# FFN weights cast to bf16 in DRAM ahead of use, in a fused attention and FFN block on eight cores

## What was changed

After the two bias loads, which are issued when Q is done, GpSimd's queue is given 64 DMAs from the f32 array of the FFN's weights (wf_l) to a new internal DRAM array of bf16 (wfd), one for each tile, with the cast in the DMA. The ring's tiles 64 to 127 are loaded from wfd; before the first of them GpSimd waits for all 64 casts. The Wo tiles are loaded as before.

```diff
+SEMS += ["wf_c", "xs_in0", "xs_in1", "xs_in2", "x1_st0", "x1_st1", "o_st0", "o_st1"]
...
+    t["wfd"] = nc.dram_tensor("wfd", [64, 128, 2048], BF16, kind="Internal").ap()
...
     gpsimd_bias(g, t, s, m, 0)
     gpsimd_bias(g, t, s, m, 1)
+    for n in range(64):
+        g.dma_start(out=t["wfd"][n], in_=t["wf_l"][n]).then_inc(m["wf_c"], 16)
     g.wait_ge(m["tr_mm"], 32)
     g.dma_start(out=s["GA"], in_=t["ga_l"].rearrange("p (a b) -> p a b", b=68)).then_inc(m["ga_in"], 16)
     for n in range(16, 128):
...
 def gpsimd_weights(g, t, s, m, n):
-    g.dma_start(out=s[f"ring{n % NR}"],
-                in_=t["wo_l" if n < 64 else "wf_l"][n % 64].rearrange("p (a b) -> p a b", b=512)
+    if n == 64:
+        g.wait_ge(m["wf_c"], 16 * 64)
+    src = t["wo_l"][n] if n < 64 else t["wfd"][n - 64]
+    g.dma_start(out=s[f"ring{n % NR}"], in_=src.rearrange("p (a b) -> p a b", b=512)
                 ).then_inc(m[f"wt_in{n % NR}"], 16)
```

More of the change, by code:

```diff
@@ L99 @@
 SEMS += ["c_st0", "c_st1"] + [f"y_in{k}{p}" for k in range(2) for p in range(4)]
-SEMS += ["xs_in0", "xs_in1", "xs_in2", "x1_st0", "x1_st1", "o_st0", "o_st1"]
+SEMS += ["wf_c", "xs_in0", "xs_in1", "xs_in2", "x1_st0", "x1_st1", "o_st0", "o_st1"]
 SEMS += ["agg", "root", "norm", "add", "bn2", "agg2", "root2", "norm2", "xn", "xtr", "xcp",
```

## What the kernel has to compute

```python
# x: [2, 4096, 4096]; Wq, Wo, W: [4096, 4096]; 32 query heads, 4 kv heads of 128
def attn(x):
    Q = (x @ Wq.T + bq)          # 8 groups x 4 heads
    K, V = x @ Wk.T + bk, x @ Wv.T + bv
    p = softmax(Q @ K^T / sqrt(128))
    return (p @ V) @ Wo.T + bo
def ffn(h):                      # LoRA-routed linear layer
    out = h @ W.T + b
    probs = softmax(h @ gate_w.T + gate_b)      # 4 ranks (8, 16, 32, 64), top 1
    return out + (h @ A[:r].T @ B[:, :r].T for the rank r chosen per token)
x = x + layernorm(attn(layernorm(x)))
x = x + layernorm(ffn(layernorm(x)))
```

## The kernel as it stood

| what | value |
|---|---|
| median of 3 runs | 3319.66 us (3312.64 to 3374.5) |
| the profiled execution's own time | 3320.92 us |
| its span, slowest core (core 6) | 3319.3 us |
| spans of the eight cores | 3295.6 to 3319.3 us |
| granted TensorE clock, mean | 0.966 to 0.970 |
| PE matmul busy | 3034.5 us, 91% |
| ACT, DVE, POOL busy | 1438.1, 695.2, 155.9 us |
| q0, the queue of GpSimd's DMAs | 144.26 MB, 28.0% of 16 engines |
| q1, the queue of SyncE's DMAs | 134.34 MB, 12.8% of 16 engines |
| HBM read, written | 355.69 MB, 67.11 MB |

### Its profile

One profiled execution on the slowest core, in us unless ns is written; L12 is line 12 of the kernel. 1 busy time (PEld: TensorE's weight loads), 2 busy tenths in 40 slices (PEclk: granted clock), 3 DMA queues, 4 the chain that ended last, 5 costly groups with the idle time before them and its releaser, 6 DMA issues.

```text
span 3319.3 us, 51302 instructions; the slowest of 8 cores (3295.6 to 3319.3 us)
## 1 busy us (share of the span) xinstructions
PE 3034.5 (91%) x20314; PEld 1569.8 (47%) x20314; DVE 695.2 (21%) x960; ACT 1438.1 (43%) x1471; POOL 155.9 (5%) x297
## 2 busy tenths in 40 slices
PE   6999999999999999999999999999999657999960
PEld 2344444444443666666666666644444333444430
DVE  1111211565654000000000000010110444011033
ACT  2332331000001999999999999920000333000022
POOL 2001000000001000000000000000101000010000
PEclk9999999999999999999999999999999878999985
DMA  9634541354444500000000000026566897546589
GB/s 158 110 58 70 93 80 32 51 77 66 75 68 86 91 2 2 14 1 2 2 1 2 1 2 2 2 56 119 102 129 147 228 248 202 118 99 131 145 228 300
DMA packets 89405, 281.88 MB, mean 85 GB/s; under 512 B 11592, under 2 KB 16856, under 8 KB 84568
## 3 DMA queue, kind: packets, MB, share of 16 engines
q0 software_dynamic: 37328, 144.26, 28.0%
q1 hardware_dynamic: 51848, 134.34, 12.8%
HBM read 355.69 MB, written 67.11 MB: 127 GB/s over the span
## 4 chain that ended last, share of the span: by engine, by line
PE 79%; DMA 9%; ACT 5%; DVE 4%; issue 2%; SPq 1%; POOL 0%; DVEq 0%; ACTq 0%; POOLq 0%
PE ps L594 23%; PE ps L478 14%; PE ps L446 13%; PE ps L490 12%; PE ps L375 11%; ACT probs L953 4%; DMA xb<-x_tm 3%; DMA out<-yl 2%; DMA X<-x_l 1%; DVE tm L755 1%; DMA xb<-x1d 1%; PE ps L351 1%; DMA x1d<-yl 1%; PE ps L604 1%; PE ps L271 1%
## 5 line engine op out<-in xcount | busy, mean ns | idle before, releaser
L953 ACT ACTIVATE probs<-ps,negc 128x1024 bf16<-128x1024 f32 x1024 | 1038.4, 1114 | 56.3 <-PE ps L478 53.6
L594 PE MATMUL ps<-ring,QA 128*128 128x512 bf16 x4096 | 918.2, 381 | 0.9 <-DVE QA L742 0.9
L490 PEld LDWEIGHTS ps<-VA,probs 128*128 128x128 bf16 x8192 | 545.5, 97 | 300.7 <-issue 69.7
L490 PE MATMUL ps<-VA,probs 128*128 128x129 bf16 x8192 | 641.6, 220 | 39.1 <-DVE tm L755 38.7
L594 PEld LDWEIGHTS ps<-ring,QA 128*128 128x128 bf16 x4096 | 400.8, 98 | 482.9 <-issue 11.8
L478 PE MATMUL ps<-QA,KT 128*128 128x512 bf16 x2048 | 609.2, 378 | 8.8 <-ACT probs L953 3.6
L446 PE MATMUL ps<-X,WQ 128*128 128x512 bf16 x2048 | 448.6, 380 | 0.0
L970 ACT ACTIVATE cst<-ps 128x512 f32<-128x512 f32 x112 | 66.7, 597 | 697.8 <-PE ps L604 684.4
L446 PEld LDWEIGHTS ps<-X,WQ 128*128 128x128 bf16 x2048 | 199.2, 98 | 241.8 <-issue 5.4
L940 ACT ACTIVATE qsq<-QA 128x1024 bf16<-128x1024 bf16 x32 | 33.8, 1057 | 454.5 <-DVE QA L725 454.5
L679 DVE TENSOR_REDUCE red<-WQ 128x128 f32<-128x4096 bf16 x32 | 228.3, 7136 | 0.0
(11 more groups left out here) (141 smaller groups left out, 1142.6 us busy)
## 6 DMA issues: line engine op xcount, KB each, us to landing
X<-x_l POOLq DMA_DIRECT2D x64, 512.0 KB, 20.7
WQ<-wq_l POOLq DMA_DIRECT2D x32, 1024.0 KB, 9.6
ring<-wo_l POOLq DMA_DIRECT2D x64, 512.0 KB, 19.7
ring<-wf_l POOLq DMA_DIRECT2D x64, 512.0 KB, 18.7
xb<-x_tm SPq DMA_DIRECT2D x32, 512.0 KB, 13.3
xb<-x1d SPq DMA_DIRECT2D x32, 512.0 KB, 12.1
y1d<-cst SPq DMA_DIRECT2D x56, 256.0 KB, 6.0
y2d<-cst SPq DMA_DIRECT2D x56, 256.0 KB, 4.4
```

The source lines that it names most:

```text
L490: ins = pe.matmul(acc(ps, j), s["probs"][:, n % 4, j * 128:(j + 1) * 128], s["VA"][:, h // 8, kc, 0:129], start=(kc == 0 and j % 3 == 0), ...
L594: ins = pe.matmul(ps[:, bank, :], s["QA"][:, 4 * kg + kb, blk], s[f"ring{n % NR}"][:, kb, :], start=(kg == 0 and kb == 0), stop=False, ski ...
L953: sc.activation(s["probs"][:, n % 4, :], halves(ps, 2 * (n % 2)), AF.Exp, bias=s["negc"][:, n // 32:n // 32 + 1], scale=SCALE).then_inc(m[ ...
```

## Expected

TensorE was taken to fill the projections, leaving room only in the turn, where its waits chain back through transfers. Gains of 8 + 2 = 10 us off 3319.7, casts hidden in attention, gave 3310 us, range 3285 to 3342.

## Timing with the edit

The kernel needs nearly the same time, 0.46% more.

The changed kernel takes 3331.94 us (median of 5 runs) where the kernel before takes 3315.34 us: a ratio of 1.0046, 95% interval 1.0027 to 1.0066, so it is slower by about 15 us. The forecast was 3310 us, a little faster. In some executions of any of these kernels some cores run at a lower granted clock and take longer, so ratios are of the faster executions alone, and the kernels of the first four experiments, beside which the kernel before took 3338.7 us at best with two cores at 0.96 (the other six at most 3306.3 us), are compared by stretches.

The account below looks back on a forecast made before the run.

Parts of the forecast that it names:

- the cost is hidden if attention holds it: Attention: 64 casts at 4.8 us take 307 us of 930, with the DMA engines busy 1%, so they cost nothing.
- casts that hold up instruction loads: Attention: casts delaying instruction loads, a way to slower said to cost less than the late queue's some 95 us.
- The way named as the strongest to slower: Copies to DRAM over 14.5 us per tile; at 16 us, Wo tiles come some 95 us late, time about 3410 us.
- The gain in the turn: Turn, 2600 to 2800 us: bf16 ring loads in place of f32 save 8 + 2 = 10 us.
- a third to a half of the first load's 20.6 us: Turn: what the xb load beside the first eight ring loads may give back, say 8 us.
- The first group of eight ring loads: Eight FFN tiles issued near 2590 us, beside the first xb load; about 38 us of transfer, halved to about 19.
- the second group: Eight more FFN tiles near 2733 us, late in the turn, worth say 2 us.
- the one of 25.7 us: Later long xb load in the turn: said to run when no ring load does, so it stays.
- The projections outside the turn: TensorE busy 190.0 of 190 us before the turn and 150.0 of 150 after, so lighter loads give nothing.

Follow-up runs that it names:

- the first four experiments: Changed kernel with f32 ring loads, 3346.6 us; only eight casts, 3317.7; one cast at a time, 3288.8; padded bf16 rows giving short packets, 3286.1 (fastest runs).

## Afterwards

### Why the prediction was wrong

The forecast was about 10 us faster: no cost in attention, because the DMA engines were idle there and 64 casts would take some 307 us of 930, and 10 us gained in the turn between the two projections. Measured was 15 us slower. The loss and the gain are separate: with the casts kept and the ring loading f32 as before, attention took 1129.9 us and the stretch with the turn 619.9 us; with the bf16 loads and only eight casts they took 1098.1 and 597.0.

**The main cause.** The casts slow attention by 39 us (1094.1 to 1132.8 us from the first to the last score matmul, median of eight cores). They are issued in 31 us and keep the DMA queue full for 313 us, as packets of 32 KB written and 64 KB read, one to an engine and cast, so each holds its engine for about 4.7 us. While they run TensorE stops every 14.1 us, for up to 3.5 us, with no semaphore to wait for: 32.0 us on the profiled core, and its mean granted clock is 0.96 there in place of 1.00. What it waits for is its own code, which comes over the same DMA engines. The stops lie 256 TensorE records apart, which is what one 16 KB packet of the instruction queue q8 stands for (43772 records, 171 packets), and 91 of 98 stops on six cores end 1.0 to 1.7 us after such a packet has ended. How the remaining 7 us of the 39 divide, with the lower clock as the likely part, is not shown.

Two runs show what makes the code late. With the rows of the bf16 array padded, so that the packets are 4 KB written, at the same DMA share of 1.01 and 116 GB/s in place of 114, attention takes 1096.1 us. With the long packets kept but one cast issued in 15 us, it takes 1094.4 us. Both together, long packets and a full queue, are needed for the loss. The packet records say how near it is: a block of code was there 8.5 us ahead of its use in the kernel before (median), 1.3 us with the long packets back to back, where TensorE waits, 2.0 us with the short ones back to back, and 8.5 us with the long ones one at a time.

**The step that failed first: "the cost is hidden if attention holds it".** The count of the casts' time was right (307 us forecast, 313 measured), there was even more room than the 930 us of the prediction, as attention begins at 1074 us and not at 1240, and the casts ended 770 us before attention did. But the step asked only whether the transfers had room, not who else used the DMA engines. The page of the kernel before had a line for that user:

```profile
q8 instruction: 171, 2.80, 0.3%
```

The prediction named "casts that hold up instruction loads" as a way to slower, said of it only that it would cost less than another way's 95 us, and put it at nothing in the sum. It cost 39 us.

**The way named as the strongest to slower,** that a cast to DRAM takes over 14.5 us and the queue runs late into the Wo projection, did not come: issued one at a time a cast took 5.7 us, in a full queue 4.9.

**The gain in the turn was right in kind and half its size.** Forecast 10 us, measured 22.8 (622.6 to 599.8 us from the first Wo matmul to the last gate); with bf16 loads and only eight casts 25.6. The loads shrank as forecast: the first eight FFN tiles took 35.9 us from the first issue to the last landing, and take 19.0 (forecast 38 and 19). Of the 22.8, 12 us come ahead of the first transpose (439.4 to 427.5 us from the first Wo matmul). On the chain of waits of the kernel after, core 2 (start us, us, what), the first xb load that VectorE waits for takes 6.44 us, and took 20.61 before (by core 14.6 to 20.6 us before, 4.3 to 6.4 after):

```profile
2621.69 6.44 DMA xb<-x_tm
...
2650.86 16.82 DMA xb<-x_tm
...
2697.12 25.00 DMA xb<-x_tm
```

The mis-sized terms: a third to a half of the first load's 20.6 us was counted, two thirds came back. The first group of eight ring loads was placed near 2590 us; it is issued from 2566.4 us on and still moving at 2602, over most of the load of xb issued at 2585. In the kernel after, the group has landed 0.3 us after that load's issue. And the second group was placed at 2733 us, late in the turn, worth 2 us. The trace before has it earlier, on GpSimd's timeline (start us, us, what), here with the xb load that it met from the chain of waits:

```profile
2566.38 0.53 POOL L1087 DMA_DIRECT2D ring<-wf_l  x1 [49.91 <-PE ps L594]
...
2662.00 0.53 POOL L1087 DMA_DIRECT2D ring<-wf_l  x1 [88.53 <-PE ps L594]
...
2676.95 0.53 POOL L1087 DMA_DIRECT2D ring<-wf_l  x1 [8.34 <-PE ps L604]
...
2665.34 23.28 DMA xb<-x_tm
```

So these loads, the last of which landed at 2710 us, met the xb load of 23.3 us, which the prediction left out, and the one of 25.7 us at 2690, which it took to be free of ring traffic. VectorE's waits for xb in the turn, in all, fell from 70.5 us (core 6) to 46.7 us (core 2); over the eight cores they were 59.4 to 70.5 us and are 36.5 to 46.7. The 25.00 us load beside the second group stayed long, so less of the gain is there than at the first.

**What held.** The projections outside the turn gave nothing: 407.3 and 407.6 us from the last gate to the last FFN matmul, though the DMA share fell from 0.61 to 0.37 between 3000 and 3150 us.

**The pages.** The Trainium skill (DMA: Bandwidth & Descriptors, "Queues, rings and completion order") states that an engine goes round its queue rows packet by packet and finishes a packet before it switches. The runs agree where they can be read: a 1 MB load of K on the other queue, issued while the casts ran, landed in 32.5 us with the long packets back to back, in 15.5 us with the short ones back to back and in 8.8 us with the long ones one at a time; the kernel before had 4.7 us for it (the profiled core of each).

### What to carry to other kernels

"The DMA engines are idle in this stage" is not the whole question: TensorE also fetches its code over them, here a block in 14 us. Bulk copies moved under compute should be in short packets, or issued one at a time behind progress of the compute, which left the code its whole lead of 8.5 us where short packets left 2.0, and a copy from DRAM to DRAM of contiguous rows is the one to look at, since here it merged into packets of 32 KB; the profile's packet counts show it. With the rows padded the same change made the kernel faster, by 0.8% (ratio 0.9918, 0.9877 to 0.9959). When a large change moves the time by half a per cent, split both traces into stages before explaining the half per cent: here it was +39 and -23 us.

### What the runs showed of the hardware

- One contiguous cast of 1 MB of f32 to 0.5 MB of bf16 in DRAM became 16 data packets of 32 KB written; padding the rows made 128 of 4 KB, at nearly the same rate (114 and 116 GB/s while the queue was full).
- TensorE took 256 of its own records, sequencer's included, to each 16 KB packet of q8 (43772 to 171), and where that packet came late it stood still until 1.0 to 1.7 us after the packet's end (91 of 98 waits). Undisturbed, a block's packet had ended a median of 8.5 us before its use.
- These waits came with a queue of several long packets: 32.0 us in all on the profiled core with 64 casts at once, up to 7.1 us with four at a time, against 1.9 us with short packets and none with one long cast at a time.
- With eight cores casting at once a 1 MB tile took 4.9 us of a full queue and landed in 5.7 us when each core had one at a time, from DRAM to DRAM; the 2 MB tiles of Wq took 9.6 us from DRAM to SBUF, about the same per byte.
